# Expert loop: where the second unit's activations are turned and cast

### What is the reference?

```python
gu = jnp.einsum('ech,ehf->ecf', buf, w13)      # rows of each expert, up
g, u = jnp.split(gu, 2, axis=-1)
act = jax.nn.silu(g) * u
eo = jnp.einsum('eci,eih->ech', act, w2)       # down
routed = jnp.zeros_like(x).at[tok].add(eo[sorted_eid, pos] * flat_w[order][:, None])
```

### What was edited?

On TensorE the transposes of unit 1's activations stand behind the first matmul of unit 0's down product, where they stood behind the second. On ScalarE the casts of both units' activations come first, and then both row blocks of the next round (weight copy and cast); before, the two kinds alternated. VectorE's remainders get the same order.

```diff
--- before.py
+++ after.py
@@ -2614,9 +2614,9 @@
                 pe.wait_ge(eo_sb, OPEN + 2 * i + s - 1)
                 for f in range(KI):
                     nc.tensor.matmul(obank[s], hi[:, f, :], w2p[0][:, at, f, :], start=f == 0, stop=False)
-                    nc.tensor.matmul(obank[s], hi[:, f, :], w2p[1][:, at, f, :], start=False, stop=False)
                     if between and f == 0:
                         between()
+                    nc.tensor.matmul(obank[s], hi[:, f, :], w2p[1][:, at, f, :], start=False, stop=False)
                 pe.wait_ge(at_lo, 2 * i + s + 1)
                 for f in range(KI):
                     last = nc.tensor.matmul(obank[s], lo[:, f, :], w2p[0][:, at, f, :], start=False, stop=f == KI - 1)
@@ -2731,12 +2731,11 @@
             def round_of(i, q, more=True, before=None):
                 silu(i, 0)
                 silu(i, 1)
-                turned_act(i, 0)
-                if more:
-                    turned(i + 1, 1 - q, 0)
-                turned_act(i, 1)
-                if more:
-                    turned(i + 1, 1 - q, 1)
+                for s in range(2):
+                    turned_act(i, s)
+                for s in range(2):
+                    if more:
+                        turned(i + 1, 1 - q, s)
                 for s in range(2):
                     act.wait_ge(eo_ps, OPEN + 2 * i + s + 1)
                     if not more:
@@ -2829,11 +2828,10 @@
                 gated(r, 1)
                 turned_act(r, 0)
                 nexts = [(2 * r + 1 + s, split_of(2 * r + 1 + s)) for s in range(2)] if more else []
-                if more:
-                    turned(r + 1, 0)
                 turned_act(r, 1)
-                if more:
-                    turned(r + 1, 1)
+                for s in range(2):
+                    if more:
+                        turned(r + 1, s)
                 if not more:
                     return
                 scatter_rows(r, q, before)
```

### Where does the old version spend its time?

How to read it: one execution, slowest core, us unless ns; L and a number is a source line. 1 busy time by engine, 2 the same in 40 slices (tenths; PEclk the granted TensorE clock), 3 DMA queues, 4 the chain that set the end, 5 groups by cost and what they waited for, 6 DMA issues and landing times. The chain is left out here.

```text
span 1133.6 us, 21999 instructions
## 1 busy us (share of the span) xinstructions
PE 1058.0 (93%) x6039; PEld 807.7 (71%) x6040; DVE 843.6 (74%) x1588; ACT 486.4 (43%) x1021; POOL 444.1 (39%) x355
## 2 busy tenths in 40 slices
PE   7999789989996999999899989999999999999997
PEld 6999756544443569888787756777777787777763
DVE  5659557969998558778897996868688686866646
ACT  3343235245562269788422073333333333334320
POOL 0000013225541201766861002666566666566620
PEclk9999899999998899989899999999999999999999
DMA  7434540433333587573165315889799899887659
GB/s 280 162 117 176 178 151 3 86 67 70 59 63 77 188 298 253 184 259 123 43 245 189 82 40 195 210 198 262 194 254 258 209 253 257 205 208 185 130 129 359
DMA packets 148190, 195.51 MB, mean 172 GB/s; under 512 B 62985, under 2 KB 80777, under 8 KB 148144
## 3 DMA queue, kind: packets, MB, share of 16 engines
q1 hardware_dynamic: 130512, 156.61, 43.5%
q0 software_dynamic: 17632, 38.32, 16.9%
HBM read 136.56 MB, written 50.34 MB: 165 GB/s over the span
## 5 line engine op out<-in xcount | busy, mean ns | idle before, releaser
L2521 POOL DMA_INDIRECT y_d<-tail,x_ox x78 | 141.3, 1811 | 124.7 <-ACT tail L2747 103.5
L1794 POOL DMA_INDIRECT e_rows<-r_d,x_ix x80 | 105.0, 1312 | 107.0 <-issue 97.7
L2597 PE MATMUL x_h<-x_w_hi,x_t_hi 128*128 x320 | 125.5, 392 | 0.0
L2598 PE MATMUL x_h<-x_w_lo,x_t_hi 128*128 x320 | 125.3, 392 | 0.0
L2599 PE MATMUL x_h<-x_w_hi,x_t_lo 128*128 x320 | 125.0, 391 | 0.0
L1778 DVE TENSOR_TENSOR x_w_lo<-w,x_w_hi (+2 forms) x65 | 112.7, 1734 | 9.3 <-ACT x_w_hi L2721 1.7
L2712 ACT ACTIVATE e_rows<-x_h 128x256 f32<-128x256 f32 x80 | 30.8, 384 | 176.6 <-PE x_h L2599 176.6
L226 POOL TENSOR_TENSOR ln_rstd<-ln_ve,powers 128x2 f32<-128x2 f32 (+1 forms) x40 | 35.3, 883 | 168.1 <-DVE ln_ve L220 168.1
L1778 DVE TENSOR_TENSOR x_t_lo<-x_xb,x_t_hi 128x512 fp32r<-128x512 f32 x79 | 54.6, 692 | 44.2 <-ACT x_t_hi L2707 42.5
L2616 PE MATMUL x_o<-x_w_hi,x_avt_hi 128*128 x160 | 74.0, 463 | 1.1 <-issue 1.1
L1638 DVE SCALAR_TENSOR_TENSOR raw<-h_qk,h_d 128x768 f32<-128x768 f32 x64 | 58.2, 951 | 22.0 <-ACT h_d L1405 9.9
(11 more groups left out here) (434 smaller groups left out, 2665.7 us busy)
## 6 DMA issues: line engine op xcount, KB each, us to landing
w<-in_L_ffn_w SPq DMA_DIRECT2D x32, 1024.0 KB, 9.5
w<-in_L_ffn_w SPq DMA_DIRECT2D x32, 512.0 KB, 8.8
h_negm<-negm_d SPq DMA_DIRECT2D x15, 1024.0 KB, 7.5
raw<-in_L_ffn_w SPq DMA_DIRECT2D x3, 2816.0 KB, 16.1
x_res<-in_x SPq DMA_DIRECT2D x8, 512.0 KB, 5.6
ctx_in<-in_ctx SPq DMA_DIRECT2D x8, 512.0 KB, 3.6
kt_d<-ct SPq DMA_DIRECT2D x8, 512.0 KB, 5.5
vc_d<-ctx_in SPq DMA_DIRECT2D x8, 512.0 KB, 2.6
```

Source lines behind the costliest of these rows:

```text
L1794: nc.gpsimd.indirect_dma_start(out=xg[q][s], out_offset=None, in_=r_d, in_offset=bass.IndirectOffsetOnAxis(ap=ix[q][:, s:s + 1], axis=0), ...
L2521: nc.gpsimd.indirect_dma_start(out=y_d[s], out_offset=bass.IndirectOffsetOnAxis(ap=ox[q][:, s:s + 1], axis=0), in_=eo[q][s][:], in_offset= ...
L2597: nc.tensor.matmul(hbank[s], hi[:, k, :], w13p[0][:, at, k, :], start=k == 0, stop=False)
L2598: nc.tensor.matmul(hbank[s], hi[:, k, :], w13p[1][:, at, k, :], start=False, stop=False)
```

### How long did it take before?

| what | value |
|---|---|
| time, median of 3 runs | 1140.03 us (1134.36 to 1140.83) |
| the profiled execution: its time, its span | 1135.46 us, 1133.6 us |
| TensorE, VectorE, ScalarE, GpSimd busy | 93%, 74%, 43%, 39% of the span |
| 940 to 980 us: TensorE, VectorE, ScalarE, GpSimd busy | 39.64, 28.62, 15.18, 24.01 of 40.00 us |
| granted TensorE clock, 700 to 1100 us | 1.00 |
| start of unit 0's activation transposes | 903.39, 913.14, 923.39, 933.16, 943.43 us |
| start of unit 1's activation transposes | 905.00, 914.80, 925.01, 934.82, 945.04 us |

### What did the forecast say?

The prediction took TensorE to set the expert loop's pace, with VectorE's chain closing late in split rounds: 30 x 0.33 is +10 us, ten others give back about 2, so +8 us: 1148 us, range 1136 to 1158.

### Did it help?

Run time went up by 1.4%.

| | time (median) | ratio to the kernel before | 95% interval |
|---|---|---|---|
| before | 1138.4 us | | |
| changed | 1155.0 us (1153.14 to 1155.62) | 1.0145 | 1.0113 to 1.0177 |

The change costs 16.6 us, 1.45%. The profiled execution has a span of 1153.0 us; the span of before was 1133.6 us. The whole difference of 19.4 us lies in the expert loop: from the first to the last of the 40 second transposes it takes 389.65 us before (704.93 to 1094.58) and 409.12 us after (704.00 to 1113.12). The granted TensorE clock from 700 to 1100 us is 1.00 in both.

The account below looks back on a forecast made before the run.

Parts of the forecast that it names:

- TensorE sets the pace, and the change removes its wait ahead of the second down product: Expert loop: TensorE busy 39 of every 40 us; removing its 0.31 us idle was worth 0.1 to 0.2 us a round.
- The chain row casts, row remainders, split of weights, second gating, second transposes closes too late in the 30 rounds with a split: ScalarE to VectorE to TensorE: second gating ends 914.23; second transposes, at 914.80 before, now want it by about 914.55.
- The size of that chain: Split rounds: about 10.1 us where 9.8 before, 10.6 where 10.25 with the loop's branch; 30 x 0.33 is +10 us.
- The sum as written: Transposes-to-transposes loop in a split round: 0.47 + 0.16 + 0.10 + 0.83 + 0.10 + 0.65 + 0.69 + 6.08 + 0.48 + some 0.5.
- the forecast's own schedule: Times from the second transposes t: activation cast t+0.47, first row t+1.20, second row t+2.13, VectorE's low part done t+3.47.
- some 0.5 of gaps and hand-overs: Last term of the split round's sum: about 0.5 us for gaps and hand-overs between its steps.
- The 6.1 us called a split: VectorE's gapless stretch up to the second gating, read as a 6.1 us split of weights; 6.08 in the sum.
- The rounds without a split give back about 2 us: The other ten of 40 rounds, without a split of weights, were to give back about 2 us in all.
- The strongest way to the other side, that VectorE's chain closes in time and each round keeps 0.15 us: Counter-case: VectorE has more slack than read, its chain closes in time, each round keeps 0.15 us, for 1134 us.

### Why the prediction had the side and the mechanism right, and about half of the size

The main cause, outright: the change puts both row casts of the next round behind both activation casts on ScalarE. The second row's remainder on VectorE then ends 3.63 us behind the second transposes instead of 2.67, and everything behind it comes later. With this order alone, and TensorE's transposes in their old place, the kernel took 1157.9 us against 1135.7; with the transposes moved alone it took 1133.8.

- **TensorE sets the pace, and the change removes its wait ahead of the second down product.** Right. 10.7 us of that wait are gone from the trace between 740 and 1080 us. It is the order of the casts that removes it: with TensorE's transposes moved alone 11.5 us of it stood there, with the casts' order changed alone 1.7 us. What TensorE gained there it lost again at two other waits.
- **The chain row casts, row remainders, split of weights, second gating, second transposes closes too late in the 30 rounds with a split.** Right, and the largest part of the loss. In each of these rounds but the earliest the second transposes load 0.04 to 0.06 us behind the end of the second gating; before, the gating had ended 0.05 to 0.40 us ahead of them. With the split of the down weights shortened by about 1.1 us in both kernels the change costs 0.5% instead of 1.45%, so by estimate this chain is about 10.7 us of the 16.6; the intervals of the runs leave that open by 5 to 6 us either way.
- **The size of that chain.** Too small: forecast 10.1 and 10.6 us a round, 0.33 us more than before; measured 10.41 and 10.79, which is 0.59 and 0.62 more; over all 30 such intervals of the trace the rise is 17.0 us, from 299.9 to 316.9, where 10 were forecast. Two terms were short. The register read between the activation cast and the first weight copy was put at 0.25 us and took 0.50, so the row remainder came 3.63 us behind the transposes and not 3.47. And the way from there to the end of the second gating was read as 6.56 us (907.67 to 914.23) from one quick round; 6.73 us is usual in a round that does not turn the loop (947.71 to 954.44 before, 939.51 to 946.25 after), and 7.10 in one that does. With these figures 3.63 + 6.73 + 0.05 gives the measured 10.41. The sum as written also dropped a term: up to the end of the second row's remainder its parts make 3.00 us, where the forecast's own schedule had 3.47. The missing 0.47 is made up by the "some 0.5 of gaps and hand-overs", of which the trace shows 0.05, so the total of 10.1 came out as 3.47 + 6.56 would give it. The 6.1 us called a split also hold the first gating.
- **The rounds without a split give back about 2 us.** Wrong, and the step that failed in kind. Over the nine such intervals the time rose by 2.5 us, from 89.7 to 92.2: the three that do not turn the loop gave back 0.3 us, and the six that turn it lost 2.7. So of the 11.4 us that the loop lost beyond the forecast 8, about 7 lie in the rounds with a split and 4.5 here. The sum had followed only the second row's remainder. The first row's remainder is late as well: it ended 1.0 us ahead of the up products before and now ends 0.18 us ahead of the first one's start, in rounds with and without a split, and TensorE stands some 0.35 us there. Where neither a split nor a turn of the loop stands in the round, it is still 0.1 us shorter than before (9.77 against 9.86); where the loop turns, TensorE stands longer ahead of the next transposes as well (1.01 us against 0.33 in rounds without a split). The stand ahead of the up products was made alone in the kernel before, by letting the first up product wait for both rows: 1160.3 us against 1136.6. There the way from the second transposes to the up products grew by 0.37 us or a little more; in the changed kernel it grew by about 0.25, and what is left for this stand beside VectorE's chain is, by the same rough estimate, 5.8 us.
- **The strongest way to the other side, that VectorE's chain closes in time and each round keeps 0.15 us.** It did not happen here, but a gain of that size comes once the row casts come sooner. With the two weight copies moved behind the row casts the changed kernel took 1128.9 us, 0.74% below the kernel before, and rounds of 9.66 instead of 9.82 us. The weight copies were not moved in the kernel before, so how much of this gain is the removed wait and how much the copies' new place is not shown.

The time, 1155.0 us, is 7 us above the predicted 1148 and within 1136 to 1158. The forecast rise of 8 us was half of the measured 16.6. "Slower by over 1%", which came, had a chance of 0.28, and "within 1%" had 0.66.

The run with the weight copies moved behind the row casts also bears on the Trainium skill, "TensorE: Matmul & The Clock Gate", section "Architectural detail: the array is 16× 32×32, not 1× 128×128": ScalarE's queue is strictly first in, first out, while TensorE's is much deeper. The trace agrees as to ScalarE: a copy of one column, 0.19 us long, with a register read held the next row cast back until it was through. No run here shows how deep TensorE's queue is.

### What carries over to other kernels?

Before you put an engine's work for the next round behind its work for this one, follow every consumer of what is put back, the first piece as well as the last, to the next place where the bottleneck waits. A chain that closed with 0.2 to 0.3 us to spare per round does not bear 0.9 us more. And keep small operations that need a register read behind the casts that others wait for: here that order alone was worth 2.2% between two kernels with the same instructions (1.0145 against 0.9926 of the kernel before).

### What did the runs show of the hardware that was not expected?

- A register read ahead of a ScalarE instruction showed as 0.20 us of issue behind a 0.58 us cast, 0.25 to 0.36 us behind the second activation cast in the kernel before, and 0.50 us behind a short 0.38 us cast that ScalarE had itself waited for. With the weight copies moved behind both row casts, 1.08 us of work, the first of them showed no idle time and the second 0.32 us. So it depends on what ran ahead; why was not tried.
- A stand of TensorE ahead of the up products costs more than its length where the loop turns, and less where it does not. With the wait for both rows the way from the first up load to the next transposes took 6.4 to 6.7 us in those rounds and 5.8 to 6.1 us before, for the same 24 matmuls; in rounds that do not turn it took 5.5 to 5.7 us against 5.5. Nearly all of the rise is idle time ahead of the transposes (1.07 and 1.35 us against 0.64 and 0.33); the matmuls themselves take no longer. The Trainium skill, "Runtime: NRT & Kernel Launch", section "Instruction fetch mechanics", says that a taken branch out of the window already fetched makes the sequencer fetch anew; no run here tells that from the register reads.
